# A graph kernel's pair products, contracted over 64 partitions with 25 key columns instead of over 128 with 50

## The edit

The key one-hots have 25 columns a pair instead of 50, on both halves of the partitions. Each product of a pair is split in two, of 64 partitions each, that write to two different PSUM banks: six products a pair, two of 50 columns and four of 25. ScalarE reads the same number of elements from the banks in another arrangement. A placeholder in on-chip memory grows so that what lies behind it stays where it was.

```diff
-KEYS = 2 * NT
+KEYS = NT
 GP = 8
-PW = 1024 // GP
+PW = 2 * KEYS
...
-        past_gl = sb(s2, "past_gl", [P, (P + KEYS) * (QN - TWO)], BF16)
+        past_gl = sb(s2, "past_gl", [P, (P + 2 * KEYS) * (QN - TWO) + BLOCKS * KEYS * QN * 2 + 2 * KEYS], BF16)
...
-                    cells = pair(g % 2).rearrange("p (j c) -> p j c", c=PW)
+                    cells = bank[g % 2][:, :, 0:GP * PW].rearrange("p s (j c) -> p j s c", c=PW)
                     node = u * 2 * QN + g * 2 * GP
-                    counts = cells[:, :, 0:KEYS].rearrange("p j (s h) -> p h j s", s=2)
+                    counts = cells[:, :, :, 0:KEYS].rearrange("p j s h -> p h j s")
...
-                    sums = wst[:, v, node * NT:(node + 2 * GP) * NT].rearrange("p (j c) -> p j c", c=KEYS)
-                    nc.scalar.copy(sums, cells[:, :, KEYS:2 * KEYS]).then_inc(evacs, 1)
+                    sums = wst[:, v, node * NT:(node + 2 * GP) * NT].rearrange("p (j s c) -> p j s c", s=2, c=KEYS)
+                    nc.scalar.copy(sums, cells[:, :, :, KEYS:2 * KEYS]).then_inc(evacs, 1)
...
                     for n in range(GP):
                         m, i = divmod(g * GP + n, TWO)
-                        lo = oh_lo[:, u, m, :, i]
-                        cells = pair(g % 2)[:, n * PW:n * PW + 2 * KEYS]
-                        T.matmul(cells, lo, oh_key[:, u, m, 0:2 * KEYS, i], start=True, stop=False, skip_group_check=True)
-                        for w in (1, 2):
-                            ins = T.matmul(cells[:, KEYS:2 * KEYS], lo, oh_key[:, u, m, (1 + w) * KEYS:(2 + w) * KEYS, i],
-                                           start=False, stop=w == 2, skip_group_check=True)
+                        for w in range(3):
+                            a, b = (0, 2) if w == 0 else (1 + w, 2 + w)
+                            for s in range(2):
+                                rows = slice(s * SLOTS, (s + 1) * SLOTS)
+                                cells = bank[g % 2][:, s, n * PW:(n + 1) * PW]
+                                ins = T.matmul(cells if w == 0 else cells[:, KEYS:2 * KEYS], oh_lo[rows, u, m, :, i],
+                                               oh_key[rows, u, m, a * KEYS:b * KEYS, i], start=w == 0, stop=w == 2,
+                                               skip_group_check=True)
                     ins.then_inc(groups, 1)
...
-    keys = np.where((r[:, None] >= SLOTS) == (np.arange(KEYS)[None] >= NT), np.arange(KEYS)[None] % NT + 1, -1)
+    keys = np.broadcast_to(np.arange(KEYS) + 1, (P, KEYS))
```

More of the change, by code:

```diff
@@ L53 @@
 assert sum(n for _, n in WG) == NW and all(n % 2 == 0 for _, n in WG)
-assert EC * P == EP and NQ % 2 == 0 and 2 * KEYS <= PW and 2 * SLOTS == P
+assert EC * P == EP and NQ % 2 == 0 and GP * PW <= 512 and 2 * SLOTS == P
 BIG = 2.0 ** 100
```

## The computation

```python
h = relu(layernorm(x))
# layer 0: a weighted sum over a node's edges
nb = h[src] @ W_N.T + b_N
x = x + relu(h @ W_S.T + b_S + segment_sum(nb * exp(-edge_weight)[:, None], dst))
h = relu(layernorm(x))
# layer 1: attention over a node's edges
logits = sum((h @ Wq + bq)[dst] * (h @ Wk + bk)[src], -1) / sqrt(128)
ex = exp(logits - segment_max(logits, dst)[dst])
alpha = ex / segment_sum(ex, dst)[dst]
x = x + elu(segment_sum(alpha[:, None] * (h @ Wv + bv)[src], dst) + h @ Ws + bs)
```

## The kernel as it stood

| what | value |
|---|---|
| median of three runs | 969.71 us |
| profiled execution, its own time | 970.11 us |
| its span in the profile | 968.3 us |
| PE busy | 782.1 us (81%), 8696 products |
| PE weight loads busy | 664.7 us (69%) |
| DVE busy | 853.9 us (88%) |
| ACT busy | 445.6 us (46%) |
| POOL busy | 313.1 us (32%) |
| mean granted TensorE clock | 0.946 |

### One profiled run, no edit

The page is one execution under the profiler, slowest core; times in us unless marked ns, Lnnn a source line. Parts: engine busy times, 40 slices in busy tenths (PEclk is TensorE's granted clock), DMA queues, the critical chain, the costliest instruction groups (busy, mean ns, idle before and its releaser), DMA issues.

```text
span 968.3 us, 22890 instructions
## 1 busy us (share of the span) xinstructions
PE 782.1 (81%) x8696; PEld 664.7 (69%) x8696; DVE 853.9 (88%) x1034; ACT 445.6 (46%) x1008; POOL 313.1 (32%) x224
## 2 busy tenths in 40 slices
PE   0072799999999999999997878878978797878876
PEld 0051677777777777777775677877878797878866
DVE  6865999999999999999975478999998999999895
ACT  6853466666666666665663312323232322223233
POOL 5873000000000000000002324657565665657565
PEclk9996799999999999999998988999998999999898
DMA  9541113131313122221316101323232324233200
GB/s 225 151 109 46 70 70 135 68 135 68 135 68 127 76 110 93 98 105 76 127 68 260 80 1 69 114 99 133 78 138 73 141 70 141 92 120 115 96 4 10
DMA packets 19593, 96.65 MB, mean 100 GB/s; under 512 B 3010, under 2 KB 10924, under 8 KB 13036
## 3 DMA queue, kind: packets, MB, share of 16 engines
q1 hardware_dynamic: 14428, 89.19, 24.5%
q0 software_dynamic: 5136, 7.08, 3.0%
HBM read 52.05 MB, written 44.21 MB: 99 GB/s over the span
## 4 chain that ended last, share of the span: by engine, by line
POOL 28%; PE 27%; issue 26%; DVE 13%; ACT 2%; DMA 1%; DVEq 1%; POOLq 1%; ACTq 0%
POOL sm L447 20%; PE bank L1017 9%; PE bank L1007 6%; PE bank L1079 4%; PE bank L1077 4%; DVE kT L751 3%; DVE oh_key L847 3%; POOL chunk L418 3%; DVE oh_lo L842 2%; POOL win L424 2%; DVE oh_key L841 2%; PE bank L1111 1%; PE bank L1116 1%; POOL res L458 1%; POOL res L454 1%
## 5 line engine op out<-in xcount | busy, mean ns | idle before, releaser
L447 POOL TENSOR_TENSOR sm<-sm,mbc 128x896 f32<-128x896 f32 (+1 forms) x100 | 211.6, 2147 | 136.3 <-ACT mbc L624 136.3
L1079 PEld LDWEIGHTS bank<-oh_key,oh_lo 128*128 128x128 bf16 x3200 | 170.9, 98 | 48.2 <-issue 47.7
L1077 PE MATMUL bank<-oh_key,oh_lo 128*128 128x100 bf16 x1600 | 183.6, 210 | 15.9 <-DVE oh_key L847 14.4
L1077 PEld LDWEIGHTS bank<-oh_key,oh_lo 128*128 128x128 bf16 x1600 | 156.1, 98 | 52.8 <-ACT gst L577 28.7
L1142 PE MATMUL bank<-qT,kT 128*128 (+1 forms) x1250 | 172.5, 294 | 17.2 <-DVE sm L886 16.2
L1079 PE MATMUL bank<-oh_key,oh_lo 128*128 128x50 bf16 x3200 | 184.2, 188 | 0.0
L1017 PE MATMUL bank<-wsb,hvb 128*128 128x512 f32 (+1 forms) x350 | 167.9, 562 | 19.5 <-DVE kT L751 19.2
L577 ACT ACTIVATE gst<-bank 128x400 f32<-128x400 f32 x200 | 101.2, 506 | 164.0 <-PE bank L1079 164.0
L1142 PEld LDWEIGHTS bank<-qT,kT 128*128 128x128 f32 x1250 | 160.9, 207 | 22.2 <-DVE sm L886 16.2
L1152 PE MATMUL bank<-vals,sm 128*128 128x129 f32 x1250 | 169.2, 290 | 3.1 <-DVE sm L893 2.9
L1152 PEld LDWEIGHTS bank<-vals,sm 128*128 128x128 f32 x1250 | 161.2, 206 | 3.8 <-DVE sm L893 3.8
(11 more groups left out here) (114 smaller groups left out, 682.7 us busy)
## 6 DMA issues: line engine op xcount, KB each, us to landing
gt<-gst SPq DMA_DIRECT2D x25, 1600.0 KB, 5.4
gl_sb<-gt SPq DMA_DIRECT2D x25, 1600.0 KB, 6.7
records<-rec SPq DMA_DIRECT2D x1, 1612.0 KB, 6.2
out<-res SPq DMA_DIRECT2D x24, 64.0 KB, 1.5
chunk<-in_dst_rows,first_i POOLq DMA_INDIRECT x26, 3.9
win<-records,start_i POOLq DMA_INDIRECT x26, 2.8
dst_i<-in_dst SPq DMA_DIRECT2D x1, 403.0 KB, 5.8
dstn_i<-in_dst_next SPq DMA_DIRECT2D x1, 403.0 KB, 6.6
```

The lines of the kernel that those rows point to most:

```text
L447: pool.tensor_tensor(part, part, mbc[:, v % 2:v % 2 + 1, :].to_broadcast([P, n, P]), ALU.subtract).then_inc(sub_done, 1)
L1077: T.matmul(cells, lo, oh_key[:, u, m, 0:2 * KEYS, i], start=True, stop=False, skip_group_check=True)
L1079: ins = T.matmul(cells[:, KEYS:2 * KEYS], lo, oh_key[:, u, m, (1 + w) * KEYS:(2 + w) * KEYS, i], start=False, stop=w == 2, skip_group_chec ...
```

## Forecast, written ahead of the run

PE was taken to bound the pair stage. 53 us for more products and up to 60 us for height changes, partly paid back by overlap, made near 60 us slower: 1030 us, range 950 to 1095 us.

## On the chip

Slower: a run takes 10.2% more time than it did.

The changed kernel takes 1068.58 us (median of 8 runs, 1065.22 to 1070.58) against 969.83 us before: the ratio is 1.1016, with a 95% interval of 1.0999 to 1.1032. That is 98.8 us more.

A forecast was written before the change was run, and what follows sets the result against it.

The forecast's parts named there:

- PE decides, and however light DVE becomes, an unchanged PE gives back 30 us at most: Pair stage: PE needs 15.1 us a tile, 1.2 us under the 16.3 us pace; 25 tiles give back 30 us at most.
- Six products cost about 150 ns instead of 99: PE's products of a pair: 25 ns each unless the array's halves run side by side; 3.3 us a tile, 53 us more.
- The 25 ns: Time of one 50-column product in a pair, taken as near the least for one weight load and product.
- Sixteen changes between 64-row and 128-row products may cost 0.15 us each, up to 60 us: PE, sixteen times a tile: changing product height may lose about 0.15 us of overlap, up to 2.4 us a tile, 60 us.
- The eight key operations a tile save 3.9 us of DVE: DVE's key blocks shrink from 1600 to 800 elements, 983 ns to half; eight a tile save about 3.9 us.
- The way to the other side: Pair stage: halves side by side, switches free, PE 13.6 us a tile, ends 40 us earlier, 930 us; faster 0.28.
- Its two costs, of 53 and up to 60 us: On PE in the pair stage: six small products a pair, 53 us more; changes of product height, up to 60 us.
- an overlap that it put no price on: On PE: some overlap of the array's two halves should pay back part of the added cost; no size given.

## Afterwards

### Why the prediction had the direction and missed the cause

**The main cause.** The kernel became 98.8 us slower because TensorE's loop no longer stayed in its instruction memory, and each of the 11 jumps back to its head then waited for code: 3.3 us, then, 15 products on, 4.4 to 5.0 us more. Writing the loop out took the changed kernel from 1068.6 to 957.1 us, a hint that announces the jump took it to 950.2 us, and placing the loop's head at the start of a fetch block took it to 950.4 us. None of the three changes a product. The packets of the instruction queue went from 17 (before) to 121 (changed) and to 21 (hint) and 22 (placed).

**The sum, as measured.** A turn of the loop makes two tiles. In the mean of ten turns, taken between the last layer-0 products (L1017) of every second tile, it took 32.9 us before, 41.8 us in the changed kernel and 31.3 us with the hint. So the work of the change is worth 1.6 us a turn, 20 us to the good in 12 turns, and the supply of instructions costs 10.6 us at each of 11 jumps, 116 us of the 118 us between 1068.6 and 950.2. Of the 10.6 us, 3.3 + 4.7 + 0.7 are gaps. Most of the rest is the low clock: in the 4 us after one such gap it was granted 0.56, at 1.2 GHz for most of the time, where it is 1.00 a moment later. From the end of the second gap to the last product of the tile took 16.5 us in the mean, against 15.0 us for the same work with the hint.

**"PE decides, and however light DVE becomes, an unchanged PE gives back 30 us at most."** This held. PE's work a tile stayed nearly as it was, DVE fell off the limit, and with the gaps taken away the kernel gained about 19 us. The gain is a wait that went: PE stood 0.8 us in each tile for DVE's addition to `kT`, 19.2 us in 24 times before, and only once, 0.8 us, with the hint.

**"Six products cost about 150 ns instead of 99."** This step failed. The trace's records of the hinted kernel show the two halves' products starting 3 ns apart, and the next two 26 ns after those (medians): in the group from 305.78 us the first eight start at 0, 3, 40, 43, 65, 68, 92 and 95 ns. A pair takes 81 ns, where its three products took 100 ns before. The 25 ns were read rightly as the price of one small product; the mistake was to apply it to both halves in turn. The Trainium skill ("TensorEngine Tiling (Array Packing)", Key Properties) says that different tiles of the array can load weights and multiply in parallel; the trace agrees, with 3 ns between the starts of the two halves. The prediction counted 53 us more for this step. It brought 64 x 19 ns = 1.2 us less a tile, 30 us in 25 tiles.

**"Sixteen changes between 64-row and 128-row products may cost 0.15 us each, up to 60 us."** Right in kind, and set as a bound: they cost a little over half of it. From a group's last product to the first transpose it is 102 ns with the hint, against 25 ns before; from the start of the last part of the product (L1017) to the next group 525 against 429 ns (medians). Put down to the two changes around a group, that is 77 and 96 ns, eight times a tile 1.4 us, and 35 us in 25 tiles. The cheaper products pay nearly all of it back: one group with its transposes and product takes 2.24 us against 2.19.

**"The eight key operations a tile save 3.9 us of DVE."** They fell from 983 to 567 ns, not to half, so 8 x 0.416 = 3.3 us. As DVE was off the limit afterwards, this made no difference.

**The way to the other side** (halves side by side, a pair in three times 25 ns, switches free, 930 us) had the products right, at 81 ns, and only the switches wrong: 950 us once the code is held. It was given a chance of 0.28, and it did not come out because of a term that stood in no step of the prediction: the 48 products of a group, with their weight loads, are 96 instructions where there were 48, and code that does not stay in the instruction memory has to be waited for. That the forecast of 1030 us lay on the right side, with a range that held the time, was luck. Its two costs, of 53 and up to 60 us, which it took down to near 60 us together for an overlap that it put no price on, came out as 30 us less and 35 us more, nearly nil together. The missing term was 118 us.

**What the page of before could have told.** It had 17 instruction packets for about 12 turns of a loop, so the loop was held then. The diff doubles the body's product instructions. The Trainium skill ("Runtime: NRT & Kernel Launch", Instruction fetch mechanics) puts TensorE's instruction memory at 2048 instructions, refilled in blocks of 256 (16 KiB), and says that a taken branch to a target outside the current window of two blocks forces a fetch before work goes on. The trace agrees on the block (1.98 MB in 121 packets, 16.4 KB each) and on a fetch after the jump (3.3 us), but not on a window of two: the loop before, of about 980 instructions or nearly four blocks, jumped back with no packet between 150 and 510 us. On size, the runs show that being below 2048 is not enough: the body of 1740 instructions was fetched again in each turn until its head was placed or the jump announced. The same section calls crossing a block mostly hidden; the kernel with the loop written out agrees, with some 6 us of waits for code between 120 and 500 us.

**What stays open.** How long a loop may be without hint or placement was not measured: 980 and 1230 instructions were held, 1740 and 1940 were not. Why the hint keeps the whole loop in place, rather than only fetching its head early, is not shown; that it does is, by the 21 packets. A likely reading is that fetching ahead past the loop's end pushes the head out. The 9 packets of each turn speak for it, as 1740 instructions are an estimated 6.8 blocks of 256, and lie in eight at most. That this pushes the head out, and that the hint or the placement prevents it, is only argued.

### What to carry to other kernels

Count the instructions of a loop body when a change splits operations, and compare the packets of the instruction queue before and after: a loop that is fetched anew in each turn shows there first, and as idle time of one engine at the head of the turn, with no release, or a wrong one, named for it. If it is fetched anew, announce the jump or place the loop's head; here either brought 118 us. Where the profile names an engine as the one waited for in such a gap, check that against the timeline of that engine. And only with the gaps away can a change be judged by its own work, which here was 2% to the good (970 to 950 us).

### What the runs showed of the hardware

- Products of 64 rows on the two halves of the array, written to different banks, ran side by side: the two started 3 ns apart, and the next two 26 ns after those. A group of 48 with their weight loads took 0.72 us, the change back to 128 rows included, where 24 products of 128 rows took 0.79 us.
- Going from 128-row to 64-row products cost 96 ns, and going back 77 ns.
- A jump of TensorE back to code that was not held cost 3.0 to 3.4 us, and 4.4 to 5.0 us more where the next block was reached 15 products later; in the kernel before, with four tiles a turn, it cost 3.2 to 4.2 us once; a stream without jumps, 95 packets in all, cost some 6 us in 380 us.
- TensorE's loop of about 1740 instructions was fetched anew in each turn, with 9 packets of 16 KB, where the changed kernel had it. With its head at the start of a fetch block, or with the jump announced, it was fetched once and no packet moved between 150 and 490 us.
- A DVE product of a one-hot block of 800 bf16 elements took 567 ns, one of 1600 took 983 ns: halving the elements saved 42%.
